# The head of a fused attention and expert kernel: statistics a chunk ahead, copies issued ahead of the max rows, TensorE kept at work in the first steps

**Trace summary.** The page is one execution under the profiler, slowest core; times in us unless marked ns, Lnnn a source line. Parts: engine busy times, 40 slices in busy tenths (PEclk is TensorE's granted clock), DMA queues, the critical chain, the costliest instruction groups (busy, mean ns, idle before and its releaser), DMA issues.

```text
span 193.5 us, 5221 instructions
## 1 busy us (share of the span) xinstructions
PE 137.2 (71%) x1673; PEld 112.1 (58%) x1673; DVE 122.7 (63%) x380; ACT 90.6 (47%) x208; POOL 90.5 (47%) x133
## 2 busy tenths in 40 slices
PE   7577748999988992899786421000699999999940
PEld 2243436878676771677564320000699999999930
DVE  5696756675788996389959278820156766757520
ACT  3374653033778784267775100000555666657310
POOL 8945480577485524101502727671014555545460
PEclk9996995555899999579999655555579999999996
DMA  5699900143234478135430101431202222222000
GB/s 148 181 267 257 223 14 3 36 132 93 83 99 112 114 222 266 52 114 169 171 110 3 44 15 44 124 97 44 66 25 65 56 56 59 74 57 69 29 0 0
DMA packets 17992, 18.34 MB, mean 95 GB/s; under 512 B 2944, under 2 KB 15747, under 8 KB 17952
## 3 DMA queue, kind: packets, MB, share of 16 engines
q1 hardware_dynamic: 15104, 14.50, 28.1%
q0 software_dynamic: 1280, 2.25, 3.7%
q10 hardware_dynamic: 1584, 1.29, 2.4%
HBM read 8.80 MB, written 3.26 MB: 62 GB/s over the span
## 4 chain that ended last, share of the span: by engine, by line
PE 48%; issue 23%; ACT 11%; DVE 6%; SPq 4%; DMA 3%; POOL 3%; ACTq 0%; POOLq 0%; DVEq 0%
PE pair L1154 11%; PE bank L1068 7%; PE pair L1164 6%; PE bank L1164 5%; ACT probs L660 5%; PE bank L1114 4%; PE pair L1043 3%; PE pair L1056 3%; DMA x<-in_x 2%; ACT oT L668 2%; DVE wexp L753 2%; PE pair L1146 1%; PE bank L1008 1%; PE pair L985 1%; SPq L353 1%
## 5 line engine op out<-in xcount | busy, mean ns | idle before, releaser
L802 DVE TENSOR_REDUCE smax<-pair 128x8 f32<-128x1024 f32 x32 | 38.7, 1221 | 11.6 <-PE pair L1056 11.1
L571 POOL DMA_INDIRECT out<-ctxT,tokens x23 | 23.4, 1018 | 33.7 <-DVE ctxT L967 19.2
L660 ACT ACTIVATE probs<-pair 128x1024 f32<-128x1024 f32 x32 | 32.5, 1016 | 11.2 <-PE pair L1043 11.2
L1154 PE MATMUL pair<-ctxT,q_stack 128*128 128x128 f32 x184 | 26.1, 288 | 0.0
L1154 PEld LDWEIGHTS pair<-ctxT,q_stack 128*128 128x128 f32 x184 | 24.0, 204 | 0.0
L524 POOL DMA_INDIRECT rows_dram<-routed,rowpos x16 | 15.7, 978 | 14.2 <-DVE routed L901 9.2
L960 DVE TENSOR_SCALAR q_stack<-pair,q_stack 128x128 f32<-128x128 f32 x46 | 13.9, 345 | 12.8 <-PE pair L1154 12.8
L706 ACT ACTIVATE q_stack<-pair,q_stack 128x128 f32<-128x128 f32 x46 | 14.4, 364 | 15.2 <-PE pair L1154 15.2
L696 ACT ACTIVATE q_stack<-q_stack 128x128 f32<-128x128 f32 x23 | 11.3, 492 | 20.3 <-DMA q_stack<-rows_dram 20.3
L1068 PE MATMUL bank<-probs,vall 128*18 128x128 f32 x512 | 18.9, 293 | 0.6 <-ACT probs L660 0.6
L1146 PE MATMUL pair<-first_pack,q_stack 128*128 128x128 f32 x23 | 6.8, 294 | 17.0 <-ACT q_stack L696 16.2
(11 more groups left out here) (165 smaller groups left out, 276.9 us busy)
## 6 DMA issues: line engine op xcount, KB each, us to landing
wexp<-in_wexp SPq DMA_DIRECT2D x8, 514.0 KB, 3.7
k_stack<-k_part SPq DMA_DIRECT2D x24, 128.0 KB, 3.3
q_stack<-q_part SPq DMA_DIRECT2D x24, 128.0 KB, 3.0
q_stack<-rows_dram SPq DMA_DIRECT2D x23, 68.5 KB
x<-in_x SPq DMA_DIRECT2D x4, 256.0 KB, 4.2
ctxT<-in_ctxT SPq DMA_DIRECT2D x3, 256.0 KB, 4.9
out<-ctxT,tokens POOLq DMA_INDIRECT x23
late_pack<-in_late ACTq DMA_DIRECT2D x1, 329.5 KB, 5.2
```

Source lines behind the costliest of these rows:

```text
L571: pool.indirect_dma_start(io["out"], bass.IndirectOffsetOnAxis(ap=tokens[t % R][:, :].bitcast(u32), axis=0), result[t % R], None, bounds_c ...
L660: nc.scalar.activation(probs[s % 2][:, t].rearrange("p h g q -> p (h g q)"), shifted_pair[:, :], ACT.Exp, scale=HD ** -0.5).then_inc(s_exp, 1)
L802: V.reduce_max(smax[q % 2][:, :, CHUNK * t:CHUNK * (t + 1)], score_pair[t][:, :].rearrange("p (h g k) -> p h g k", h=2, g=CHUNK), axis=AX.X)\
L1154: ins = M(out, w1cur[k.u][:, c * P:(c + 1) * P], rowsT[k.u], start=True, stop=True)
```

**Starting point.**

| | us |
|---|---|
| median of 3 runs | 194.13 (193.94 to 195.11) |
| the profiled execution | 195.58 |
| its span, first to last instruction | 193.5 |
| busy: TensorE, VectorE, ScalarE, GpSimd | 137.2, 122.7, 90.6, 90.5 |
| mean granted clock of TensorE | 0.824 of 2.4 GHz |
| DMA traffic | 18.34 MB, mean 95 GB/s |
| attention products and maxima: L1056, L1043, L1068 (TensorE), L802 (VectorE) | 15.4, 14.0, 18.9, 38.7 |
| experts' first and second product: L1154, L1164 (TensorE) | 26.1, 13.8 and its other bank |
| powers of the head: L466 (GpSimd), four | 4.4 |

**Reference program.**

```python
def xattn(query, key_, value, Wq, bq, Wk, bk, Wv, bv, Wo, bo):   # query: layernorm(x), key_ and value: ctx_1024
    Q, K, V = heads(query @ Wq.T + bq), heads(key_ @ Wk.T + bk), heads(value @ Wv.T + bv)
    scores = einsum('bhqd,bhkd->bhqk', Q, K) / sqrt(8)
    return merge(softmax(scores) @ V) @ Wo.T + bo
def ffn(x, gate_w, gate_b, w1, b1, w2, b2):                      # x: layernorm(x)
    scores = softmax(x @ gate_w + gate_b)
    topk_s, topk_i = top_k(scores, 2)
    ...
    for i in range(8):
        h = relu(xf * wi @ w1[i] + b1[i])
        out = where(wi > 0, h @ w2[i] + b2[i], out)
x = x + tanh(g_xattn) * xattn(layernorm(x), ctx_1024, ctx_1024, ...)
x = x + tanh(g_ffn) * ffn(layernorm(x), ...)
```

**Change tried.**

- SyncE: the loads of `x` and context are issued at once, without the wait for context 0, and `x` chunk 3 earlier. High parts of chunks 1, 2 and 3 and the rest of chunk 1 are issued before the first max row; the remaining parts of chunk 2 follow max rows 1 and 2, of chunk 3 max rows 4 and 5.
- GpSimd: the powers of chunk 1 come directly after those of chunk 0; clears of chunk 1 stand between the later powers, those of chunks 2 and 3 after the last power, between and behind the `lower_parts` of chunk 1.
- VectorE: statistics of chunk c + 1 are taken ahead of the rows of chunk c; the rows are made by a scalar_tensor_tensor whose second input is `rstd` as a broadcast tensor, instead of a tensor_scalar.
- ScalarE and TensorE: the order in the head is changed in the same sense; the query projection of a chunk comes behind the key projection of the next and ahead of its turn.
- TensorE: in steps 0 to 2, after each half of score products, two products of a matrix of ones with 512 columns go into a bank that nobody reads (`spin`).

```diff
-WARM = 10
+WARM, WARM_STEP = 10, 2
...
+        LATE_FILLS = {1: ("k", 2), 2: ("q", 2), 4: ("k", 3), 5: ("q", 3)}
...
             load_x(0)
-            sp.wait_ge(s_cin[0], 16)
             load_x(1)
             load_ctx(1)
             load_x(2)
+            load_x(3)
             load_ctx(2)
             minus_rows(0)
             fill("k", 0, 0)
-            load_x(3)
             load_ctx(3)
...
-            minus_rows(1)
-            fill("k", 1, 0)
-            fill("q", 1, 0)
+            for c in range(1, CHUNKS):
+                minus_rows(c)
+                for n in "kq":
+                    fill(n, c, 0)
+            for n in "kq":
+                fill(n, 1, 1)
+                fill(n, 1, 2)
             for m in range(SEQS):
...
-                if m < 2:
-                    fill("kq"[m], 1, 1)
-                    fill("kq"[m], 1, 2)
-                elif m < 2 + 4 * (CHUNKS - 2):
-                    c, step = 2 + (m - 2) // 4, (m - 2) % 4
-                    if step == 0:
-                        minus_rows(c)
-                    if step % 2 == 0:
-                        fill("kq"[step // 2], c, 0)
-                    else:
-                        fill("kq"[step // 2], c, 1)
-                        fill("kq"[step // 2], c, 2)
+                if m in LATE_FILLS:
+                    n, c = LATE_FILLS[m]
+                    fill(n, c, 1)
+                    fill(n, c, 2)
...
             clear("k", 0)
             clear("q", 0)
-            clear("k", 1)
             for c in range(CHUNKS):
...
-                if c == 0:
-                    clear("q", 1)
-                elif c < LAST:
-                    clear("kq"[c - 1], 2)
+                if 0 < c < LAST:
+                    clear("kq"[c - 1], 1)
...
             lower_parts("k", 1)
+            clear("k", 2)
             lower_parts("q", 1)
+            clear("q", 2)
+            clear("k", LAST)
+            clear("q", LAST)
...
-                    ins = V.tensor_scalar(xn[:, b, :], x[:, b, :], mv[:, b, 0:1], rstd[:, b:b + 1], ALU.subtract, ALU.mult)
+                    ins = V.scalar_tensor_tensor(out=xn[:, b, :], in0=x[:, b, :], scalar=mv[:, b, 0:1],
+                                                 in1=rstd[:, b:b + 1].to_broadcast([P, D]), op0=ALU.subtract, op1=ALU.mult)
...
             first_stats(0)
-            first_rows(0)
+            first_stats(1)
             dve.wait_ge(s_key, 16)
             take_rest("k", 0)
-            first_stats(1)
+            first_rows(0)
+            first_stats(2)
             low_part("k")
+            first_rows(1)
+            take_rest("k", 1)
             dve.wait_ge(s_first, 16)
-            take_rest("k", 1)
             take_rest("q", 0)
-            first_rows(1)
+            first_stats(3)
             low_part("q")
             for c in range(2, CHUNKS):
-                first_stats(c)
+                first_rows(c)
                 take_rest("k", c)
                 take_rest("q", c - 1)
-                first_rows(c)
...
-            for c in range(CHUNKS):
+            turn(0)
+            for c in range(1, CHUNKS):
+                key(c)
+                query(c - 1)
                 turn(c)
-                if c < LAST:
-                    key(c + 1)
-                query(c)
-                if c < LAST:
-                    value(c + 1)
+                value(c)
+            query(LAST)
...
+            def spin(into, times):
+                for k in range(times):
+                    M(into, onesb[:, :], onesb[:, 0:1].to_broadcast([P, CT]), start=True, stop=True)
...
                         ins.then_inc(s_s1, 1)
+                        if q < LAG_S2:
+                            pe.wait_ge(s_rest["k"], CHUNKS)
+                            spin(bank[5], WARM_STEP)
```

More of the change, by code:

```diff
@@ L539, in _ @@
                 elif n == 2:
-                    clear("k", LAST)
                     add_bias(0)
@@ L546, in _ @@
                 elif n < 8:
-                    if n == 5:
-                        clear("q", LAST)
                     add_bias(n - 4)
@@ L628, in _ @@
             middle("k")
+            normalise(1)
             turn_out(0)
+            high("k", 1, bk)
             values(0)
-            high("k", 1, bk)
             act.wait_ge(s_first, 16)
@@ L634, in _ @@
             act.dma_start(packs["half"][:, :], io["half"]).then_inc(s_half, 16)
-            normalise(1)
+            turn_out(1)
             middle("q")
             act.dma_start(packs["late"][:, :], io["late"]).then_inc(s_w, 16)
-            for c in range(1, LAST):
-                turn_out(c)
-                high("k", c + 1, bk)
-                values(c)
-                high("q", c, bq)
-                normalise(c + 1)
-            turn_out(LAST)
+            for c in range(2, CHUNKS):
+                normalise(c)
+                high("k", c, bk)
+                high("q", c - 1, bq)
+                values(c - 1)
+                turn_out(c)
             values(LAST)
```

**Predicted.** No engine was full throughout; step 12's wait for chunk 3 copies and the head's waits for statistics bound it. Gains 6.44 + 3.7 = 10.1 us took 195.58 to 185.5, 184.0 us against the median 194.13; range 180.0 to 187.7.

**Effect.** The kernel now needs 3.3% less time.

The changed kernel takes **187.64 us** (median of 4 runs, 186.97 to 188.17) against 194.03 us (193.20 to 195.11) for the kernel before in the same job: ratio 0.967, 95% interval 0.961 to 0.972. That is faster by 6.4 us. The forecast was 184.0 us with a range of 180.0 to 187.7; the result stands at its upper edge, 3.6 us above the point. The profiled execution spans 186.1 us, 7.4 less than the 193.5 before. In a later job with 6 runs of the changed kernel and 11 of the one before, both medians were the same to 0.4 us (187.78 and 193.68) and the ratio was 0.976 (0.969 to 0.983). Some executions took longer than others of the same kernel, most of them at a lower mean clock; the ratios leave them out, the medians don't, and the traced execution of the kernel before (195.58 us at 0.824) is one of them.

What follows compares the result with a forecast made beforehand.

Steps and rivals of the forecast that it cites:

- Step 12 (6.44): Steps 12 and 13: earlier chunk 3 copies remove the 4.15 us wait and half clock behind it, worth 6.44 us.
- The head (attention at 23.7, chunk 3's turn at 21.1): Before attention: statistics a chunk ahead bring chunk 3's turn to 21.1 and attention to 23.7, 6.3 us earlier.
- The wait for max row 0: Step 3: row 0 behind 27 DMAs of 0.638 us lands at 37.3; step 3 gains 3.7 us, not 6.3.
- rival 4: Step 3: row 0 at 39.3 to 41 through crowded DMA engines or a slipping head; 186 to 187.7 us, chance 0.19.
- GpSimd's clears (0.3 us): First split of maxima: GpSimd free at 27.9, VectorE's maxima done at 27.6; costs 0.3 us ahead of row 0's wait.
- The new form of the rows (0.60): Head, VectorE: the new row form takes 0.6 us, between bounds 0.59 and 2.00, free of clears but held by `lower_parts`.
- Spins (0) and clock: Steps 0 to 2: 12 spins priced 0; full clock should hold through step 2, then be lost for steps 3 and 4.
- rival 2: Steps 3 and 4: clock survives the wait or returns by step 4; 2.5 us less, 181.5 us, chance 0.16.

Runs made afterwards that it cites:

- that experiment: Changed kernel with VectorE's copy of the token numbers moved behind step 3: 187.76 us, ratio 0.986.
- The kernel with groups of three, early rows and no spins: Changed kernel with three DMAs per max row, chunk 0's rows ahead of chunk 1's statistics, token-number copy behind step 3, no spins: 184.97 us, ratio 0.966.
- the kernel with the fills alone: Kernel before with only the new order of SyncE's fills and GpSimd's clears, old head kept: 191.04 us, ratio 0.999.

**Why the prediction was nearly right, and where it fell short.**

The result is inside the range by 0.06 us, and the median of the later job (187.78) is outside it by as much: that it is inside is luck. The terms, one by one:

**Step 12 (6.44).** Right. Steps 12 and 13 went from 13.18 to 7.05 us, 6.13 us; the 0.3 short of it is that step 12 itself takes 77.11 - 73.43 = 3.68 and not 3.37 us. No other wait took its place. The 13.18 come from the one trace of the kernel before, an execution of 195.58 us; whether the wait costs as much in its executions near 190 us was not traced.

**The head (attention at 23.7, chunk 3's turn at 21.1).** Wrong by 2.9 and 2.2 us, and this is the step that made the point too low. The prediction priced the loads that are no longer held back at 0 to 1 us, hidden; and it took chunk 1's statistics, now ahead of chunk 0's rows, to start as early as they had. With the loads issued at once they land late: VectorE got to chunk 1's statistics at 8.11, having waited 1.51 us for `x`, and to chunk 0's rows at 10.65 instead of the 8.6 to 8.9 forecast. The groups of transfers, KB each and us from issue to landing, of the kernel before:

```profile
x<-in_x SPq DMA_DIRECT2D x4, 256.0 KB, 4.2
...
value_pack<-in_value ACTq DMA_DIRECT2D x1, 64.0 KB, 4.0
```

and of the changed one:

```profile
x<-in_x SPq DMA_DIRECT2D x4, 256.0 KB, 7.4
...
value_pack<-in_value ACTq DMA_DIRECT2D x1, 64.0 KB, 7.7
```

Chunk 0's turn came at 11.93 instead of 9.5 and chunk 0's query fills ended at 20.43 instead of 17.0: 3.4 us. The later chunks did close up, at 3.8 us a chunk ((23.33 - 11.93) / 3) against the 3.85 of the estimate. The mechanism was right; the size of its first term was not. Of the 2.9 us at the start of attention, some 0.7 to 1.1 go with the clock in the head (0.76 between 10 and 20 us in this trace), which the forecast did not price; other traces of the same head opened attention at 25.48 to 25.95.

**The wait for max row 0.** Right in kind, and the price of a DMA held: 27 of them took 38.17 - 20.48 = 17.7 us, 0.655 each (0.638 forecast, 17.2). The chain of the forecast, 17.0 + 17.2 + 3.1 = 37.3, became 20.4 + 17.7 + 2.4 = 40.6. That is 3.4 us from its start and 0.5 from the queue, 0.3 of which is a wait: a fill of chunk 2's queries went out at 27.89, when GpSimd's clear of that stack ended (26.06 + 1.81 = 27.87). And 0.7 came back at the end, where the landing took 1.97 us (measured where the row was waited for) and TensorE's own work the last 0.4. That is rival 4's case, "the head slips", at the far end of its 39.3 to 41, and its 187.7 is what was measured. The page "DMA: Bandwidth & Descriptors" of the Trainium skill ("Issuing engines are not separate DMA queues"), by which the time to initiate a DMA is usually small beside the DMA itself, did not decide here. One issue is small (0.64 us, against 3.1 us to landing), but 27 on one queue add up and set the pace: without spins, taking 14 of them away moved row 0 from 37.33 to 31.52.

**GpSimd's clears (0.3 us).** Wrong in their start, right in their length. The forecast had the powers done at 17 and the clears at 27.9, 10.9 us later; measured are 20.8 and 31.36, 10.6 later. The last power was late because chunk 3's statistics began only at 17.33 on VectorE, behind two `take_rest` calls that had waited 1.61 and 0.45 us for ScalarE. What the prediction did not see besides is that VectorE's small copy would fall among three clears and that the reductions behind it would be recorded as done only with it, at 31.40. The clears alone would have held the split: without the copy it started at 30.63, right behind the last of them, with the maxima done at 29.79. Hardly any of this reached step 3 (0.3 us in that experiment), since row 0, ready at 33.2, went out at 38.17; what the copy costs with the row early was not measured by itself.

**The new form of the rows (0.60).** Right in size: L747 took 0.60 to 0.61 us in chunks 0 to 2. But none of the three lies beside a clear in this trace, and neither did the two instructions that the forecast reasoned from (9.84 and 10.50, behind the clear that ended at 9.78). The kernel with groups of three, early rows and no spins has the test: in chunk 1 the form ran at 14.21, inside a clear (13.68 to 15.48), and took 0.60 us, where the old form took 2.00 beside one. In chunk 3 it took 1.51 us. VectorE, then GpSimd:

```profile
21.23 1.51 DVE L747 SCALAR_TENSOR_TENSOR wexp<-x,mv,rstd 128x128 f32<-128x128 f32 x2
```

```profile
21.40 1.20 POOL L472 TENSOR_TENSOR k_part<-k_rest,k_part 128x512 bf16<-128x512 f32 x1
```

It ran beside `lower_parts`, which reads SBUF. The rule of the Trainium skill ("SBUF — State Buffer", "Who interferes with whom"), that two SBUF inputs contend with a GpSimd instruction that reads SBUF, said beside which instruction. The size was taken from L479's row, at most 1.16 us once; measured 1.51 - 0.60 = 0.91.

**Spins (0) and clock.** Right as a price, 187.90 without them against 187.64, for the reason given: they stood in a wait. In what they buy the forecast was that the clock holds through step 2; it was lost at 32 us, ahead of step 2, in both traces of the changed kernel. Steps 3 and 4 cost 9.22 us, as forecast, in the first and 8.29 in the second, where the clock came back ahead of step 3: a part of rival 2 does happen.

**What was not asked.** The prediction took the change as one piece. It did not ask which few lines of it would do alone; the rows it had in hand (a head that won 6.3 us and a queue that gave 2.6 back) already said that the new order of fills spends a good part of what the new head earns.

**What to carry to other kernels.**

A small transfer that the critical path waits for must not stand behind bulk on an in-order queue: count what is ahead of it times the issue of one (here 27 x 0.655 us), and spread the bulk in groups that fit into one step. When a change has several parts, cost the smallest one that removes the wait by itself, and cost each other part with that one in place. Landing times hold only for the order of loads that they were read from: with all loads issued at once those of `x` took 7.4 instead of 4.2 us and the value weights 7.7 instead of 4.0, so no part of the new head could be planned from the old ones. And an execution is not the kernel: the same code opened attention, or got its clock back, up to 1 us apart from one trace to the next, so a wait should be read from its own start.

**What the runs showed that I had not expected.**

A 128 x 16 copy within SBUF on VectorE took 3.27 us beside back-to-back clears of GpSimd, 0.17 us in the kernel before and 0.47 us far from them; and the reductions behind it, which read the accumulators and took 2.34 us without it, were done only when it was. In the same place in the kernel with the fills alone the copy took 2.99 us. In both it ended with the last of the clears that followed each other without a gap (31.39 and 31.36 us; 33.92 and 33.88). Each time it had started inside one clear and was held through the next as well. And in these traces an instruction behind it that reads only accumulators is recorded as done, and releases TensorE, no earlier than the copy.
